# Moving the subtraction behind x_lo from VectorE to GpSimd in an FFT-free long convolution

## The chip, the cores and the metric

One core of a Trainium2 chip runs the kernel. The metric is device time in microseconds. TensorE does the matrix products, ScalarE and VectorE empty PSUM and prepare operands, GpSimd is a further engine that can do elementwise work on SBUF, and SyncE issues the transfers.

## The reference

Each of 64 channels of an image batch x (4 images, 256 x 256) is convolved with a two-dimensional filter that is the outer product of two one-dimensional filters of 256 taps. The filters come from two small networks with sine activations, times a decay.

```python
hx = _implicit_filter(z, Xw1, Xb1, Xw2, Xb2, Xw3, Xb3, Xwo, Xfreq, t, deltas)
hy = _implicit_filter(z, Yw1, Yb1, Yw2, Yb2, Yw3, Yb3, Ywo, Yfreq, t, deltas)
k = jnp.einsum('ijk,imk->ijmk', hx, hy)[0]
k = jnp.transpose(k, (2, 0, 1))
k_f = jnp.fft.rfft2(k, s=(fft_size, fft_size)) / fft_size
u_f = jnp.fft.rfft2(x.astype(jnp.float32), s=(fft_size, fft_size))
y = jnp.fft.irfft2(u_f * k_f, s=(fft_size, fft_size))[..., :L, :L]
out = y + x * bias[:, None, None]
```

## The kernel before

Since the filter is separable, the kernel multiplies each image by a 256 x 256 Toeplitz matrix along one axis (stage 1, into PSUM tensor `psz`) and then along the other (stage 2, into `psy`). The matrices are slices of the reversed filters, which are computed once at the start (L349 to L380), stored to DRAM and read back per channel as `t_stage`.

The loop goes over pairs: two images of one channel. `TURN` = 4 channels make an iteration, so `PAIRS` = 8 pairs (index `q`) per iteration and 16 iterations, 128 pairs in all. `KINDS = "DTDT"`: channels alternate between kind D, whose second stage takes the data as weights (`stage2_data`, four groups of matmuls, as in stage 1), and kind T, whose second stage takes the filter as weights (`stage2_filter`, 9 matmuls of 512 columns).

To keep fp32 precision with fast matmuls (type fp32r), each operand is split into a rounded part and the rest: `x_hi` is x rounded (ScalarE, L302), and `x_lo = x_raw - x_hi` (VectorE, L391). A product is then hi x hi, hi x lo and lo x hi (L223 to L225), and a small block in plain fp32 (L226). The same split is made for the result of stage 1 (`z_hi` on ScalarE, L311 and L313; `z_lo` on VectorE, L400 and L404) and for the filter (`t_hi` L296, `t_lo` L385).

Every engine has an order written out by hand, with semaphores between them. In body q of the loop:

- TensorE: `stage1(q + 1)`, then the second stage of q. `stage1` waits for `x_split`, and at even pairs also for `t_split` and `t_raw_done` (L231 to L236).
- ScalarE: at even q `split_t` for the next channel, then `evacuate(q + 1)` (z_hi, and z_raw for D), then `split_x(q + 2)` (x_hi).
- VectorE: at even q `split_t`, then `split_z(q + 1)` (two z_lo), then `split_x(q + 2)` (x_lo), then `finish_y(q)`: two `y_out` (L417 or L421), which add x times the bias and empty `psy`.
- SyncE: all transfers: waits for `y_done`, stores `y_out`, loads the next `x_raw` and `x_side`, and a `t_stage` at even q.
- GpSimd has no list of its own.

`x_hi` and `x_lo` have two buffers each (`q % 2`).

Of the kernel before, what the change touches and what calls it, by code (L numbers as in the profile page):

```python
# [8 lines left out]
F32 = mybir.dt.float32  # L9
F32R = mybir.dt.float32r  # L10
ALU = mybir.AluOpType
# [21 lines left out]
PAIRS = 2 * TURN  # L33
# [14 lines left out]
def build_program(nc, x, xt, networks, bias, decay, out, E, ORDER, S):  # L48
    C = x.shape[0]
    assert S == 2 * H and 2 * C == P and 2 * ORDER == P and C % TURN == 0  # L50
    ITERS = C // TURN
# [5 lines left out]
    with ExitStack() as ctx:  # L57
        def sb(name, shape, dt=F32):
            return ctx.enter_context(nc.sbuf_tensor(name, shape, dt))

        def sem(name):
            return ctx.enter_context(nc.semaphore(name))
# [19 lines left out]
        x_raw = sb("x_raw", [P, PAIRS, 2, 2, S])  # L82
        x_side = sb("x_side", [P, 2 * len(TURNED), 2, 2, S])
        y_out = sb("y_out", [P, PAIRS, 2, 2, S])
        x_hi = sb("x_hi", [P, 2, 2, S], F32R)
        x_lo = sb("x_lo", [P, 2, 2, S], F32R)
# [32 lines left out]
        x_hi_done = sem("x_hi_done")  # L119
        x_split = sem("x_split")  # L120
# [12 lines left out]
        def side_slot(q):  # L133
            return 2 * TURNED.index(q // 2) + q % 2

        block = ctx.enter_context(nc.Block())

        @block.sync
        def _(sp):
            def load_x(i, q):  # L140
                channel = TURN * i + q // 2
                src = x[bass.ds(channel, 1), q % 2, :, :].rearrange("o p e -> p (o e)")
                sp.dma_start(x_raw[:, q, :, :, :].rearrange("p a k j -> p (a k j)"), src).then_inc(x_landed[q], 16)

            def load_side(i, q):
                slot = side_slot(q)
                src = xt[bass.ds(len(TURNED) * i + slot // 2, 1), q % 2, :, :].rearrange("o p e -> p (o e)")
                dst = x_side[:, slot, :, :, :].rearrange("p h a r -> p (h a r)")
                sp.dma_start(dst, src).then_inc(side_landed[slot], 16)

            def store_y(i, q):
                channel = TURN * i + q // 2
                dst = out[bass.ds(channel, 1), q % 2, :, :].rearrange("o p e -> p (o e)")
                sp.dma_start(dst, y_out[:, q, :, :, :].rearrange("p a k j -> p (a k j)")).then_inc(y_stored[q], 16)

            def load_t(i, c):
                src = bass.AP(grev.tensor, (TURN * i + c) * GROW, [[1, P], [C * GROW, 2], [1, S]])
                sp.dma_start(t_stage[:, c, :, :], src).then_inc(t_landed[c], 16)

            sp.dma_start(nets[:, :], networks).then_inc(nets_landed, 16)  # L160
            sp.dma_start(decay_sb[:, :], decay).then_inc(tables_landed, 16)
            sp.dma_start(bias_bc[:, :], bias.partition_broadcast(P)).then_inc(tables_landed, 16)
            for q in range(PAIRS // 2):
                load_x(0, q)
            sp.wait_ge(rows_ready, 3)
            sp.dma_start(grev, grow[:, :]).then_inc(rows_stored, 16)
            sp.wait_ge(rows_stored, 16)
            first = bass.AP(grev.tensor, 0, [[1, P], [1, S]])
            sp.dma_start(t_stage[:, 0, 0, :], first).then_inc(t_first_landed, 16)
            second = bass.AP(grev.tensor, C * GROW, [[1, P], [1, S]])  # L170
            sp.dma_start(t_stage[:, 0, 1, :], second).then_inc(t_landed[0], 16)
            for c in range(1, TURN):
                load_t(0, c)
            for q in range(PAIRS // 2, PAIRS):
                load_x(0, q)
            for q in range(PAIRS):
                if q // 2 in TURNED:
                    load_side(0, q)

            def iteration(i, last):  # L180
                for q in range(PAIRS):
                    if q % 2 == 0 and not last:

                        sp.wait_ge(t_split, TURN * i + q // 2 + 1)
                        sp.wait_ge(t_raw_done, TURN * i + q // 2 + 1)
                        load_t(i + 1, q // 2)
                    sp.wait_ge(y_done, 2 * PAIRS * i + 2 * q + 2)
                    store_y(i, q)
                    if not last:
                        load_x(i + 1, q)  # L190
                        if q // 2 in TURNED:
                            load_side(i + 1, q)

            with sp.Fori(0, ITERS - 1) as i:
                iteration(i, False)
            iteration(ITERS - 1, True)
            for q in range(PAIRS):
                sp.wait_ge(y_stored[q], 16 * (ITERS + 1))
# [88 lines left out]
        def _(act):  # L287
# [37 lines left out]
            def iteration(i, last):  # L325
                for q in range(PAIRS):
                    if q % 2 == 0 and not (last and q // 2 + 1 >= TURN):
                        split_t(i, q // 2 + 1)
                    if not last or q + 1 < PAIRS:
                        evacuate(i, q + 1)  # L330
                    if not last or q + 2 < PAIRS:
                        split_x(i, q + 2)
# [2 lines left out]
                iteration(i, False)  # L335
            iteration(ITERS - 1, True)

        @block.vector
        def _(dve):
            nc.vector.memset(idle[:, :], 0.0).then_inc(idle_ready, 1)  # L340
# [41 lines left out]
            def split_t(i, c):  # L382
                dve.wait_ge(t_hi_done, TURN * i + c + 1)
                k = c % TURN
                nc.vector.tensor_tensor(t_lo[:, k, :, :], t_stage[:, k, :, :],  # L385
                                        t_hi[:, k, :, :].bitcast(F32), ALU.subtract).then_inc(t_split, 1)

            def split_x(i, pair):
                q = pair % PAIRS
                dve.wait_ge(x_hi_done, PAIRS * i + pair + 1)  # L390
                nc.vector.tensor_tensor(x_lo[:, q % 2, :, :], x_raw[:, q, :, 0, :],  # L391
                                        x_hi[:, q % 2, :, :].bitcast(F32), ALU.subtract).then_inc(x_split, 1)

            def split_z(i, pair):
                q = pair % PAIRS
                s = q % 2
                for a in range(2):
                    dve.wait_ge(z_hi_done, 2 * PAIRS * i + 2 * pair + a + 1)
                    if KINDS[q // 2] == "D":
                        nc.vector.tensor_tensor(z_lo[:, s, 0, a, :], backwards(psz[:, s, a, 0, :]),  # L400
                                                z_hi[:, s, 0, a, :].bitcast(F32),
                                                ALU.subtract).then_inc(z_lo_done, 1)
                    else:
                        nc.vector.tensor_tensor(z_lo[:, s, :, a, :], psz[:, s, a, :, :],  # L404
                                                z_hi[:, s, :, a, :].bitcast(F32),
                                                ALU.subtract).then_inc(z_lo_done, 1)

            def finish_y(i, q):
# [5 lines left out]
                for a in range(2):  # L414
# [5 lines left out]
                    else:  # L420
# [2 lines left out]
                                                       scalar=scale, in1=psy[:, s, a, :, :],  # L423
                                                       op0=ALU.mult, op1=ALU.add).then_inc(y_done, 1)

            split_x(0, 0)
            split_x(0, 1)
            dve.wait_ge(first_hi, 2)
            nc.vector.tensor_tensor(t_lo[:, 0, 0, :], t_stage[:, 0, 0, :], t_hi[:, 0, 0, :].bitcast(F32),
                                    ALU.subtract).then_inc(first_split, 1)  # L430
# [5 lines left out]
            def iteration(i, last):  # L436
                for q in range(PAIRS):
                    if q % 2 == 0 and not (last and q // 2 + 1 >= TURN):
                        split_t(i, q // 2 + 1)
                    if not last or q + 1 < PAIRS:  # L440
                        split_z(i, q + 1)
                    if not last or q + 2 < PAIRS:
                        split_x(i, q + 2)
                    finish_y(i, q)

            with dve.Fori(0, ITERS - 1) as i:
                iteration(i, False)
            iteration(ITERS - 1, True)


# [51 lines left out]
```

## Time and profile before

| | |
|---|---|
| median of 3 runs | 622.97 us (622.52 to 623.27) |
| the profiled execution: its time, its span | 622.44 us, 620.7 us |
| TensorE busy, matmuls | 609.5 us, 98% |
| VectorE busy | 440.9 us, 71% |
| ScalarE busy | 280.0 us, 45% |
| GpSimd busy | 0.2 us |
| DMA | 185.31 MB, 90.8% of 16 engines' span on the main queue |
| granted TensorE clock | 0.999 of full |

Busy time is the sum over an engine's instructions of one profiled execution. "PEld" is TensorE loading weights, which overlaps its matmuls ("PE"). A time line lists instructions with their start and duration; a value in brackets is the idle time ahead of one and what ended it. Neighbouring instructions of one kind are merged into a line with their count. The ends of matmuls are modelled, so durations of neighbours overlap; their starts are the better measure.

### The profile page before, as it was taken

To read this page: it belongs to the slowest core of one execution; us is meant where nothing else is said; L and a number is where in the kernel's file an instruction comes from. 1 tells how busy PE (TensorE), PEld (TensorE's weight loads), DVE (VectorE), ACT (ScalarE), POOL (GpSimd) and SP (SyncE) were. 2 spreads that over 40 slices of the span, in tenths; PEclk is the share of its full clock that TensorE was granted. 3 is DMA by queue.
4 is the path that set the end of the run, shared out by engine and by line. 5 is a ranking of instruction groups with operands and counts; after the bars stand their busy time and mean duration, and the time that the engine had idled before them with its cause. 6 is when DMAs were issued, how large, how long until landed. Compare 5 with 4: busy or idle time off the path is not lost.

```text
span 620.7 us, 13256 instructions
## 1 busy us (share of the span) xinstructions
PE 609.5 (98%) x4505; PEld 556.3 (90%) x4505; DVE 440.9 (71%) x745; ACT 280.0 (45%) x649; POOL 0.2 (0%) x4
## 2 busy tenths in 40 slices
PE   8999999999999999999999999999999999999997
PEld 3789999999999999999999999999999999999996
DVE  5377677677777677777677777777777777777775
ACT  2344444444444454454454454454454454454451
POOL 0000000000000000000000000000000000000000
PEclk9999999999999999999999999999999999999999
DMA  5899999999999999998999999999999999899933
GB/s 173 277 362 310 317 323 283 338 302 301 313 321 289 323 311 296 313 323 290 324 312 301 305 315 292 333 307 306 308 313 296 331 308 308 302 313 283 346 139 137
DMA packets 64089, 185.31 MB, mean 299 GB/s; under 512 B 6352, under 2 KB 22992, under 8 KB 64080
## 3 DMA queue, kind: packets, MB, share of 16 engines
q1 hardware_dynamic: 64080, 185.20, 90.8%
q8 instruction: 5, 0.08, 0.0%
q14 instruction: 4, 0.03, 0.0%
HBM read 117.87 MB, written 67.31 MB: 298 GB/s over the span
## 4 chain that ended last, share of the span: by engine, by line
PE 96%; DVE 1%; DMA 1%; issue 1%; ACT 0%; DVEq 0%
PE psz L226 18%; PE psz L223 12%; PE psz L224 10%; PE psz L225 10%; PE psy L226 9%; PE psy L261 7%; PE psy L263 7%; PE psy L262 7%; PE psy L223 5%; PE psy L224 5%; PE psy L225 5%; DMA t_stage<-filters_reversed 1%; PE psy L204 0%; DVE angle L352 0%; PE psz L217 0%
## 5 line engine op out<-in xcount | busy, mean ns | idle before, releaser
L226 PE MATMUL psz<-t_raw,x_raw 128*128 128x128 f32 x1024 | 196.6, 274 | 0.0
L223 PE MATMUL psz<-t_hi,x_hi 128*128 128x256 f32 x512 | 186.7, 365 | 4.3 <-issue 1.2
L226 PEld LDWEIGHTS psz<-t_raw,x_raw 128*128 128x128 f32 x1024 | 157.1, 189 | 0.0
L313 ACT CAST z_hi<-psz 128x512 fp32r<-128x512 f32 x128 | 75.0, 586 | 162.6 <-PE psz L226 162.6
L224 PE MATMUL psz<-t_lo,x_hi 128*128 128x256 f32 x512 | 143.8, 281 | 0.0
L225 PE MATMUL psz<-t_hi,x_lo 128*128 128x256 f32 x512 | 143.8, 281 | 0.0
L404 DVE TENSOR_TENSOR z_lo<-psz,z_hi 128x512 fp32r<-128x512 f32 x128 | 88.5, 691 | 69.1 <-ACT z_hi L313 69.1
L223 PEld LDWEIGHTS psz<-t_hi,x_hi 128*128 128x128 f32 x512 | 97.7, 191 | 27.9 <-issue 16.8
L400 DVE TENSOR_TENSOR z_lo<-psz,z_hi 128x256 fp32r<-128x256 f32 x128 | 54.3, 424 | 89.7 <-ACT z_hi L311 89.7
L310 ACT COPY z_raw<-psz 128x256 f32<-128x256 f32 x128 | 47.7, 372 | 154.7 <-PE psz L226 154.7
L226 PE MATMUL psy<-t_raw,z_raw 128*128 128x128 f32 x512 | 98.3, 274 | 0.0
L224 PEld LDWEIGHTS psz<-t_lo,x_hi 128*128 128x128 f32 x512 | 98.1, 192 | 0.0
L225 PEld LDWEIGHTS psz<-t_hi,x_lo 128*128 128x128 f32 x512 | 96.3, 188 | 0.0
L223 PE MATMUL psy<-t_hi,z_hi 128*128 128x256 f32 x256 | 93.2, 364 | 0.0
L391 DVE TENSOR_TENSOR x_lo<-x_raw,x_hi 128x512 fp32r<-128x512 f32 x128 | 87.8, 687 | 5.8
L421 DVE SCALAR_TENSOR_TENSOR y_out<-x_side,bias_bc,psy 128x512 f32<-128x512 f32 x128 | 89.7, 741 | 0.7 <-PE psy L263 0.5
L417 DVE SCALAR_TENSOR_TENSOR y_out<-x_raw,bias_bc,psy 128x512 f32<-128x512 f32 x128 | 89.5, 741 | 0.0
L261 PE MATMUL psy<-z_hi,t_hi 128*128 128x512 f32 x192 | 81.1, 422 | 0.0
L302 ACT CAST x_hi<-x_raw 128x512 fp32r<-128x512 f32 x128 | 80.2, 627 | 0.0
L226 PEld LDWEIGHTS psy<-t_raw,z_raw 128*128 128x128 f32 x512 | 78.4, 189 | 0.0
L263 PE MATMUL psy<-z_lo,t_hi 128*128 128x512 f32 x192 | 75.6, 394 | 0.0
L262 PE MATMUL psy<-z_hi,t_lo 128*128 128x512 f32 x192 | 74.9, 390 | 0.0
(39 smaller groups left out, 595.4 us busy)
## 6 DMA issues: line engine op xcount, KB each, us to landing
x_raw<-x_dram SPq DMA_DIRECT2D x128, 512.0 KB, 6.1
out_dram<-y_out SPq DMA_DIRECT2D x128, 512.0 KB, 4.3
x_side<-x_turned_dram SPq DMA_DIRECT2D x64, 512.0 KB, 6.7
t_stage<-filters_reversed SPq DMA_DIRECT2D x63, 256.0 KB, 6.8
nets<-networks SPq DMA_DIRECT2D x1, 258.0 KB, 2.7
t_stage<-filters_reversed SPq DMA_DIRECT2D x2, 128.0 KB, 3.7
filters_reversed<-grow SPq DMA_DIRECT2D x1, 192.0 KB, 1.9
decay_sb<-decay SPq DMA_DIRECT2D x1, 128.0 KB, 2.3
```

Source lines behind the costliest of these rows:

```text
L223: pe.matmul(ps, hi, t_hi[:, c, f, :], start=True, stop=False)
L224: pe.matmul(ps, hi, t_lo[:, c, f, :], start=False, stop=False)
L225: pe.matmul(ps, lo, t_hi[:, c, f, :], start=False, stop=False)
L226: return pe.matmul(ps[:, 0:H], raw, t_raw[:, c, f, :], start=False, stop=True)
L261: pe.matmul(ps, hi, z_hi[:, s, k, :, :], start=start, stop=False)
L262: pe.matmul(ps, lo, z_hi[:, s, k, :, :], start=False, stop=False)
L263: return pe.matmul(ps, hi, z_lo[:, s, k, :, :], start=False, stop=stop)
L302: nc.scalar.copy(x_hi[:, q % 2, :, :], x_raw[:, q, :, 0, :]).then_inc(x_hi_done, 1)
L391: nc.vector.tensor_tensor(x_lo[:, q % 2, :, :], x_raw[:, q, :, 0, :], x_hi[:, q % 2, :, :].bitcast(F32), ALU.subtract).then_inc(x_split, 1)
L404: nc.vector.tensor_tensor(z_lo[:, s, :, a, :], psz[:, s, a, :, :], z_hi[:, s, :, a, :].bitcast(F32), ALU.subtract).then_inc(z_lo_done, 1)
L417: nc.vector.scalar_tensor_tensor(out=y_out[:, q, a, :, :], in0=x_raw[:, q, a, :, :], scalar=scale, in1=backwards(psy[:, s, a, :, :]), op0= ...
L421: nc.vector.scalar_tensor_tensor(out=y_out[:, q, a, :, :], in0=x_side[:, side_slot(q), a, :, :], scalar=scale, in1=psy[:, s, a, :, :], op0 ...
```

## The change

x_lo is no longer computed in VectorE's list. GpSimd gets a program of its own with the same loop, which waits for the same x_hi and counts the same semaphore. The instruction, its operands and its buffers stay as they were; VectorE's list loses the two calls ahead of the loop and the one in it.

```diff
+        @block.gpsimd
+        def _(pool):
+            def split_x(i, pair):
+                q = pair % PAIRS
+                pool.wait_ge(x_hi_done, PAIRS * i + pair + 1)
+                nc.gpsimd.tensor_tensor(x_lo[:, q % 2, :, :], x_raw[:, q, :, 0, :],
+                                        x_hi[:, q % 2, :, :].bitcast(F32), ALU.subtract).then_inc(x_split, 1)
+
+            split_x(0, 0)
+            split_x(0, 1)
+
+            def iteration(i, last):
+                for q in range(PAIRS):
+                    if not last or q + 2 < PAIRS:
+                        split_x(i, q + 2)
+
+            with pool.Fori(0, ITERS - 1) as i:
+                iteration(i, False)
+            iteration(ITERS - 1, True)
+
         @block.vector
         def _(dve):
...
-            def split_x(i, pair):
-                q = pair % PAIRS
-                dve.wait_ge(x_hi_done, PAIRS * i + pair + 1)
-                nc.vector.tensor_tensor(x_lo[:, q % 2, :, :], x_raw[:, q, :, 0, :],
-                                        x_hi[:, q % 2, :, :].bitcast(F32), ALU.subtract).then_inc(x_split, 1)
...
-            split_x(0, 0)
-            split_x(0, 1)
             dve.wait_ge(first_hi, 2)
...
                         split_z(i, q + 1)
-                    if not last or q + 2 < PAIRS:
-                        split_x(i, q + 2)
                     finish_y(i, q)
```

## Rows read from the trace of the kernel before

**Rows 1.** Page, busy time of each engine, share of the span, instructions.
```profile
PE 609.5 (98%) x4505; PEld 556.3 (90%) x4505; DVE 440.9 (71%) x745; ACT 280.0 (45%) x649; POOL 0.2 (0%) x4
```

**Rows 2.** Page, the chain of work that ended last, by engine.
```profile
PE 96%; DVE 1%; DMA 1%; issue 1%; ACT 0%; DVEq 0%
```

**Rows 3.** Waits: who waited for whom, us in total, times, longest.
```profile
ACT z_hi L313 <- PE psz L226: 162.6, 128, 2.4
...
DVE z_lo L400 <- ACT z_hi L311: 89.7, 128, 1.6
DVE z_lo L404 <- ACT z_hi L313: 69.1, 128, 1.0
PEld psz L223 <- issue: 16.8, 31, 0.9
PEld psz L223 <- DVE x_lo L391: 10.6, 32, 0.3
```

**Rows 4.** Time line, TensorE's weight loads: start, duration, the instruction.
```profile
302.85 0.19 PEld L223 LDWEIGHTS psz<-t_hi,x_hi 128*128 128x128 f32 x1 [0.33 <-DVE x_lo L391]
...
307.56 0.19 PEld L223 LDWEIGHTS psz<-t_hi,x_hi 128*128 128x128 f32 x1
...
312.17 0.19 PEld L223 LDWEIGHTS psz<-t_hi,x_hi 128*128 128x128 f32 x1
...
316.90 0.19 PEld L223 LDWEIGHTS psz<-t_hi,x_hi 128*128 128x128 f32 x1 [0.51 <-issue]
...
321.47 0.19 PEld L223 LDWEIGHTS psz<-t_hi,x_hi 128*128 128x128 f32 x1 [0.33 <-DVE x_lo L391]
```

**Rows 5.** Time line, VectorE, the same stretch.
```profile
302.10 0.69 DVE L391 TENSOR_TENSOR x_lo<-x_raw,x_hi 128x512 fp32r<-128x512 f32 x1
...
304.03 0.68 DVE L385 TENSOR_TENSOR t_lo<-t_stage,t_hi 128x512 fp32r<-128x512 f32 x1
...
306.14 0.42 DVE L400 TENSOR_TENSOR z_lo<-psz,z_hi 128x256 fp32r<-128x256 f32 x1 [0.73 <-ACT z_hi L311]
306.66 0.69 DVE L391 TENSOR_TENSOR x_lo<-x_raw,x_hi 128x512 fp32r<-128x512 f32 x1
307.27 1.40 DVE L417 SCALAR_TENSOR_TENSOR y_out<-x_raw,bias_bc,psy 128x512 f32<-128x512 f32 x2
...
310.79 0.69 DVE L404 TENSOR_TENSOR z_lo<-psz,z_hi 128x512 fp32r<-128x512 f32 x1 [0.46 <-ACT z_hi L313]
311.39 0.68 DVE L391 TENSOR_TENSOR x_lo<-x_raw,x_hi 128x512 fp32r<-128x512 f32 x1
...
316.01 0.68 DVE L391 TENSOR_TENSOR x_lo<-x_raw,x_hi 128x512 fp32r<-128x512 f32 x1
...
320.72 0.69 DVE L391 TENSOR_TENSOR x_lo<-x_raw,x_hi 128x512 fp32r<-128x512 f32 x1
```

**Rows 6.** Time line, TensorE's matmuls around two starts of stage 1.
```profile
316.20 0.39 PE L262 MATMUL psy<-z_hi,t_lo 128*128 128x512 f32 x1
316.43 0.40 PE L263 MATMUL psy<-z_lo,t_hi 128*128 128x512 f32 x1
316.93 0.35 PE L223 MATMUL psz<-t_hi,x_hi 128*128 128x256 f32 x1
...
321.18 0.39 PE L263 MATMUL psy<-z_lo,t_hi 128*128 128x512 f32 x1
321.47 0.39 PE L223 MATMUL psz<-t_hi,x_hi 128*128 128x256 f32 x1
```

**Rows 7.** Groups by line and form, VectorE; then the range of x_lo's starts.
```profile
L391 DVE TENSOR_TENSOR x_lo<-x_raw,x_hi 128x512 fp32r<-128x512 f32 x128 | 87.8, 687 | 5.8
...
L429 DVE TENSOR_TENSOR t_lo<-t_stage,t_hi 128x256 fp32r<-128x256 f32 x1 | 0.4, 426 | 4.9 <-ACT t_raw L319 4.9
...
L391 DVE TENSOR_TENSOR x_lo<-x_raw,x_hi x128: 680/683/694, 14.1 to 609.3; 128x512 fp32r<-128x512 f32 x128
```

**Rows 8.** Time line of ScalarE's x_hi; then its groups for two sizes.
```profile
305.99 0.63 ACT L302 CAST x_hi<-x_raw 128x512 fp32r<-128x512 f32 x1
...
310.65 0.62 ACT L302 CAST x_hi<-x_raw 128x512 fp32r<-128x512 f32 x1
...
315.26 0.62 ACT L302 CAST x_hi<-x_raw 128x512 fp32r<-128x512 f32 x1
...
320.06 0.63 ACT L302 CAST x_hi<-x_raw 128x512 fp32r<-128x512 f32 x1
...
L302 ACT CAST x_hi<-x_raw 128x512 fp32r<-128x512 f32 x128 | 80.2, 627 | 0.0
...
L318 ACT CAST t_hi<-t_stage 128x256 fp32r<-128x256 f32 x1 | 0.4, 404 | 5.3 <-DMA t_stage<-filters_reversed 5.3
```

**Rows 9.** Groups by line, GpSimd: two of its four instructions.
```profile
L455 POOL MEMSET const-bfloat16-1.0<- 128x1 bf16 x1 | 0.1, 101 | 0.0
...
L455 POOL MEMSET const-float32-0.0<- 128x1 f32 x1 | 0.1, 98 | 0.2 <-issue 0.2
```

**Rows 10.** Time line, the first product of stage 1.
```profile
20.85 0.35 PE L223 MATMUL psz<-t_hi,x_hi 128*128 128x256 f32 x1 [0.45 <-DVE t_lo L429]
```

**Rows 11.** Busy time by stretch: from, to, length; each engine; clock, DMA share, GB/s.
```profile
6.00:8.00 2.00, 1.44 (x12) 0.62 (x11) 1.25 (x7) 0.51 (x2) 0.00 (x0) 1.00 0.96 376
8.00:10.00 2.00, 1.47 (x7) 0.49 (x5) 1.82 (x11) 0.28 (x2) 0.00 (x0) 1.00 1.00 412
```

## The prediction

> **What bounds the kernel now.** I read five views in this order. The busy table [rows 1] shows TensorE at 98% and GpSimd at nothing. The chain of work that ended last [rows 2] is 96% TensorE, so at first sight VectorE, at 71%, is nobody's limit and what it does should not matter. The table of waits [rows 3] has a small entry that says otherwise: TensorE's weight loads of the first stage (L223) waited 32 times for x_lo from L391, and 31 times for "issue". ScalarE waits only for TensorE, VectorE only for ScalarE; neither is late through its own load. So the question is how close the first product of each pair sits to its x_lo.
>
> I answer it in the time lines of one stretch of four pairs, which recurs every 18.6 us. By TensorE's weight loads [rows 4] the first stage of a pair starts at 302.85, 307.56, 312.17, 316.90 and 321.47 us, and I call the four stretches between them bodies a, b, c, d: 4.71, 4.61, 4.73 and 4.57 us, together 18.62. Body a holds first stage of a D pair, then a D second stage; b holds T first, D second; c holds T and T; d holds D and T. x_lo of the next pair ends (start plus duration, in VectorE's time line [rows 5]) at 307.35, 312.07, 316.69 and 321.41, and for the body before at 302.79. So the first weight load follows the end of x_lo by 0.21 us after a (307.35 to 307.56) and after c (316.69 to 316.90), and by 0.06 after d and before a. The difference has a reason in the code: at an even pair, stage1 passes three waits (L231, L235, L236), at an odd one a single wait. After b x_lo ends 0.10 before TensorE needs it.
>
> What TensorE could do without x_lo shows in its own last instructions [rows 6]: after c the last matmul starts at 316.43, and these follow each other by 0.23, so it was free at 316.66 and started at 316.93: 0.27 waited. After d it is 321.18 + 0.23 = 321.41 against 321.47: 0.06. Body a, which has the same products as b, is 0.10 longer (4.71 against 4.61); I take b as TensorE's own pace, since x_lo is early there. TensorE is 98% busy and nevertheless x_lo is on its path, or within 0.1 us of it, in every one of the four bodies.
>
> The loop that closes each body is therefore: first stage of pair q+1 on TensorE, ScalarE empties PSUM and then casts x_hi of pair q+2, x_lo of q+2, first stage of q+2. The second stage of pair q (2.1 to 2.3 us) is the only cover, and it is used up.
>
> **The change part by part.**
>
> *Removed from VectorE:* 128 instructions of 687 ns, 87.8 us [rows 7]. VectorE falls from 440.9 to some 353 us. By itself this is worth nearly nothing, because VectorE is idle until z_hi before every z_lo [rows 3]. It takes one small delay away: in b and c x_hi ends at 311.27 and 315.88 [rows 8], but x_lo starts at 311.39 and 316.01, since z_lo is ahead of it in VectorE's list. In a and d it follows x_hi by 0.03 (320.69 to 320.72). y_out comes up to 0.6 us earlier, and its store with it; nobody waits for either, as no wait on a transfer is in the table beyond the start.
>
> *Added on GpSimd:* 128 tensor_tensor instructions of two fp32 inputs of 512 elements a partition. GpSimd has nothing else queued behind them (four memsets at the start, [rows 9]), no DMA is issued from it, and SyncE's queue is not touched. The waits are the same in number: x_hi_done is now waited for by GpSimd and x_split is counted by it. Behind a waiting x_lo no other GpSimd work is queued; who waits for it is TensorE, with the whole of its list.
>
> *What the instruction costs there* the trace does not show. Its nearest rows: the same subtraction on VectorE, 687 ns for 512 elements and 426 for 256 [rows 7], that is 261 ns for each 256 and 165 fixed; and ScalarE, with one input, 627 for 512 and 404 for 256 [rows 8], that is 223 and 181 fixed. My assumption is that GpSimd takes its two inputs one after the other, where VectorE takes them together. Then at VectorE's pace it is 4 x 261 + 165 = 1.21 us; at ScalarE's pace and with the 0.10 us of GpSimd's own one-element memset [rows 9] as the fixed part, 4 x 223 + 100 = 0.99; as two whole VectorE instructions, 2 x 687 = 1.37. A floor for another assumption, that it takes both together, is the 0.687 of VectorE itself. I take 1.21, since the operation and its two-input form are VectorE's row. Hand-offs to and from the new engine I leave at VectorE's 0.03 and 0.06, with up to 0.09 more as the upper bound (twice as long).
>
> The Trainium skill, "GPSIMD Engine Reference", section 3.1, gives 4497 ns for a 2048-element fp32 tensor_tensor add against 2293 on VectorE, and about 2.6 cycles per element at 1.2 GHz because both inputs share one read port. No row of GpSimd here is of that kind. As an estimate from that page, the ratio 1.96 would make x_lo 1.35 us and the sum below 699, the cycles 1.11 us and 669.
>
> *The sum.* With T for the duration on GpSimd, each body is the distance from its start to the end of x_hi, 0.03, T, and the hand-off to TensorE. x_hi ends at [rows 8] 306.62, 311.27, 315.88, 320.69, so 3.77, 3.71, 3.71 and 3.79 after the starts.
> a: 3.77 + 0.03 + T + 0.21 = 4.01 + T. b: 3.71 + 0.03 + T + 0.06 = 3.80 + T. c: 3.71 + 0.03 + T + 0.21 = 3.95 + T. d: 3.79 + 0.03 + T + 0.06 = 3.88 + T. Together 15.64 + 4T, as long as T is large enough that x_lo comes last in each. With VectorE's 0.69 the formula gives 4.70, 4.64 and 4.57 for a, c, d against 4.71, 4.73 and 4.57 read, so it is fit to be used. (c is long by the 0.1 behind z_lo; b is TensorE's own 4.61.)
> T = 1.21 gives 15.64 + 4.84 = 20.48, which is 1.86 more for four pairs. 126 of the 128 x_lo lie in the loop, 31.5 groups of four: 1.86 x 31.5 = 58.6 us. The other two are early: on VectorE they start at 14.1 [rows 7], and TensorE's first product at 20.85 waits for the filter [rows 10]; even 2 x 1.37 after 14.1 leaves 4 us for a cold first instruction. So they cost nothing; that cover is the filter's way through DRAM.
> The profiled execution took 622.44 us (span 620.65): 622.4 + 58.6 = 681.0. The median of the runs, 622.97, is 0.5 above it, so I forecast **681.5 us**.
> Bounds: T = 0.99 gives 19.60, +0.98, +31, 654. T = 1.37 gives 21.12, +2.50, +79, 702, and with 0.09 more for hand-offs in each body (126 x 0.09 = 11), 713; I round up to 716, since ends read to 0.01 us enter 126 times.
>
> *Clock.* TensorE will stand idle 0.4 to 0.7 us in each body and be some 89% busy (18.2 of 20.5). In the stretches from 6 to 10 us it was busy 1.44 and 1.47 of 2.00 us and the granted clock stayed at 1.00 [rows 11], the level of 2.4 GHz. I count nothing for it.
>
> **The rivals.**
>
> *Not slower: GpSimd streams both inputs at once.* The place is x_lo between x_hi and TensorE. The point of decision: with b held at TensorE's 4.61, 11.84 + 3T + 4.61 equals 18.62 at T = 0.72. At 0.69 the bodies sum to 18.52, 0.10 less, 3 us off: 620. For it: ScalarE does 512 elements in 0.63 us with one input, and 0.72 is only 0.09 above that. Against: nothing in the trace makes an engine's second input free except on VectorE. Chance 0.03 for faster and 0.01 for a T so near to 0.72 that nothing is seen.
>
> *The two engines keep each other from SBUF.* In a and d z_lo ends at 306.56 [rows 5], x_hi at 306.62, and the first y_out, no longer behind x_lo, can start at 306.56 as its product is there. If y_out (741 ns) held what GpSimd needs, x_lo would start 0.65 late; in b and c, 0.18 late behind z_lo (ends 311.48, x_hi at 311.27), or 0.92 if y_out goes first too. That is 1.66 to 3.14 more for four pairs, 52 to 99 us: 734 to 780. For it: in the trace no GpSimd instruction runs beside one of VectorE, so nothing excludes it. Against: z_lo and y_out read one operand from PSUM. The one VectorE instruction with two SBUF tensors left in the loop is t_lo, and it starts at 304.03, 1.2 into body a, when x_lo of that body is 2.6 us away. Chance 0.07.
> The Trainium skill, "SBUF — State Buffer", section "Who interferes with whom", says that a VectorE instruction with two SBUF inputs and a GpSimd one that reads SBUF exclude each other, and one with at most one SBUF input does not. By that rule only t_lo could collide, and the sum stays.
>
> *GpSimd is much slower.* If writing rounded fp32 values were a third pass, T = 6 x 261 + 165 = 1.73, the group 22.56, +124: 747. For it: x_lo is written in a rounded type, and no row shows what that costs outside VectorE and ScalarE. Chance 0.08.
>
> *The change does not do what it says.* The wait and the count are the same and no other place makes x_lo, so the only form of this is that cover hides the longer x_lo. Rows 4 to 6 leave at most 0.1 us of cover, after b. I give it nothing of its own beyond the 0.01 above.
>
> **How the numbers follow.** Forecast case (T from 0.99 to 1.37, hand-offs as bounded) 0.81; between 0.72 and 0.99 nothing of weight; kept from SBUF 0.07; much slower 0.08; not slower 0.04. The range is the forecast case's, 654 to 716, and leaves out the 0.19 of the rest. About 0.2% is what a measurement of this kernel can tell from no change. Slower 0.96, same 0.01, faster 0.03.
>
> **What would show it.** In the profile after: x_lo on GpSimd x128 with a mean of about 1.21 us, and GpSimd busy about 155 us; VectorE about 353 us. The table of waits with TensorE's L223 waiting for GpSimd's x_lo (or "issue" behind it) in nearly every pair, and bodies of 5.22, 5.01, 5.16 and 5.09 us. On the chain x_lo, x_hi and the evacuations appear beside TensorE. z_lo 691 and 424 ns, y_out 741 ns unchanged, or the exclusion is real. The formula is wrong if the bodies are not 15.64 + 4T with T as measured; the forecast is wrong if T is not near 1.21, if VectorE's instructions stretch, or if the granted clock falls below 1.00.

## The result

The changed kernel took 695.75 us (median; 695.73 to 695.96) against 622.75 us for the kernel before, run beside it: ratio 1.117, 95% interval 1.115 to 1.119. It is 73.0 us slower. The forecast was 681.5 with a range of 654 to 716.

The page of the kernel after, busy time of each engine, the chain by engine, and the costliest group:

```profile
PE 626.9 (90%) x4505; PEld 560.0 (81%) x4505; DVE 372.8 (54%) x617; ACT 280.0 (40%) x649; POOL 163.9 (24%) x132
...
issue 72%; POOL 21%; PE 3%; DVE 1%; ACT 1%; POOLq 1%; DVEq 0%
...
L343 POOL TENSOR_TENSOR x_lo<-x_raw,x_hi 128x512 fp32r<-128x512 f32 x128 | 163.7, 1280 | 519.1 <-ACT x_hi L302 519.1
```

TensorE falls from 98% [rows 1] to 90% of a longer span, and x_lo takes 1280 ns where VectorE took 687 [rows 7]. The chain is no longer TensorE's [rows 2]: most of it is "issue", time for which that view has no releaser, so it doesn't add up to an explanation. The waits of the kernel after do (who waited for whom, us in total, times, longest):

```profile
POOL x_lo L343 <- ACT x_hi L302: 519.1, 127, 13.4
...
PE psz L223 <- POOL x_lo L343: 59.9, 126, 0.7
PEld psz L223 <- issue: 52.0, 61, 1.1
PEld psz L223 <- POOL x_lo L343: 45.5, 66, 1.0
DVE y_out L431 <- PE psy L226: 24.6, 88, 0.4
```

TensorE's weight loads now wait 66 times for x_lo and 61 times for "issue", 127 times in 128 pairs, where it was 32 and 31 before [rows 3]; its first matmul waits for x_lo 126 times. GpSimd itself waits 127 times for x_hi, 519 us in all: it is far from full, and all the same every pair waits for it. Three time lines of the kernel after show what [rows 4], [rows 5] and [rows 8] did before. TensorE's first weight load of stage 1, over the four bodies:

```profile
337.82 0.19 PEld L223 LDWEIGHTS psz<-t_hi,x_hi 128*128 128x128 f32 x1 [0.96 <-POOL x_lo L343]
...
343.19 0.19 PEld L223 LDWEIGHTS psz<-t_hi,x_hi 128*128 128x128 f32 x1 [0.68 <-issue]
...
348.33 0.19 PEld L223 LDWEIGHTS psz<-t_hi,x_hi 128*128 128x128 f32 x1 [0.42 <-POOL x_lo L343]
...
353.62 0.19 PEld L223 LDWEIGHTS psz<-t_hi,x_hi 128*128 128x128 f32 x1 [1.05 <-issue]
...
358.82 0.19 PEld L223 LDWEIGHTS psz<-t_hi,x_hi 128*128 128x128 f32 x1 [0.96 <-POOL x_lo L343]
```

GpSimd's x_lo in bodies a and b, and below it ScalarE's x_hi:

```profile
341.67 1.27 POOL L343 TENSOR_TENSOR x_lo<-x_raw,x_hi 128x512 fp32r<-128x512 f32 x1 [3.90 <-ACT x_hi L302]
346.99 1.28 POOL L343 TENSOR_TENSOR x_lo<-x_raw,x_hi 128x512 fp32r<-128x512 f32 x1 [4.04 <-ACT x_hi L302]
```

```profile
340.96 0.63 ACT L302 CAST x_hi<-x_raw 128x512 fp32r<-128x512 f32 x1
...
346.29 0.62 ACT L302 CAST x_hi<-x_raw 128x512 fp32r<-128x512 f32 x1
```

Bodies a, b, c and d are 5.37, 5.14, 5.29 and 5.20 us (before 4.71, 4.61, 4.73 and 4.57), together 21.00 against 18.62: 2.38 us for four pairs, or 75 us over 31.5 groups, near the 73.0 measured. x_hi ends at 341.59 and 346.91, and x_lo starts 0.08 us later both times; on VectorE this was 0.03. x_lo ends at 342.94 and 348.27, and the weight load follows after 0.25 (even pair) and 0.06 us (odd pair). What VectorE does beside x_lo hardly changes: z_lo takes 692 and 425 ns (before 691 and 424), y_out 743 and 748 (before 741). Its t_lo, the one instruction left there with two SBUF inputs in the loop, keeps 685 ns and starts shortly after an x_lo has ended (336.49 + 1.28 = 337.77). GpSimd, then VectorE:

```profile
336.49 1.28 POOL L343 TENSOR_TENSOR x_lo<-x_raw,x_hi 128x512 fp32r<-128x512 f32 x1 [4.07 <-ACT x_hi L302]
```

```profile
337.99 0.69 DVE L405 TENSOR_TENSOR t_lo<-t_stage,t_hi 128x512 fp32r<-128x512 f32 x1
```

### The profile page after: what moved, and what is told of

It is laid out like the page before. It is cut to its first block, busy times and chain, and to the rows that moved or that the text cites. A ratio compares the mean times of both kernels' runs of the same rounds, so it can differ in the third digit from the quotient of the medians.

```text
span 693.9 us, 13289 instructions
## 1 busy us (share of the span) xinstructions
PE 626.9 (90%) x4505; PEld 560.0 (81%) x4505; DVE 372.8 (54%) x617; ACT 280.0 (40%) x649; POOL 163.9 (24%) x132
## 4 chain that ended last, share of the span: by engine, by line
issue 72%; POOL 21%; PE 3%; DVE 1%; ACT 1%; POOLq 1%; DVEq 0%
POOL x_lo L343 21%; PE psz L226 1%; PE psz L223 1%; POOLq L342 0%; ACT x_hi L302 0%; PE psz L224 0%; PE psz L225 0%; PE psy L204 0%; DVE angle L372 0%; PE psz L217 0%; PE psy L263 0%; PE psy L261 0%; PE psy L262 0%; POOLq L57 0%; DVE nearly L389 0%
## 5 line engine op out<-in xcount | busy, mean ns | idle before, releaser
L343 POOL TENSOR_TENSOR x_lo<-x_raw,x_hi 128x512 fp32r<-128x512 f32 x128 | 163.7, 1280 | 519.1 <-ACT x_hi L302 519.1
L431 DVE SCALAR_TENSOR_TENSOR y_out<-x_raw,bias_bc,psy 128x512 f32<-128x512 f32 x128 | 95.7, 748 | 25.8 <-PE psy L226 24.6
L435 DVE SCALAR_TENSOR_TENSOR y_out<-x_side,bias_bc,psy 128x512 f32<-128x512 f32 x128 | 95.1, 743 | 14.0 <-PE psy L263 10.4
```

The lines of the kernel that those rows point to most:

```text
L343: nc.gpsimd.tensor_tensor(x_lo[:, q % 2, :, :], x_raw[:, q, :, 0, :], x_hi[:, q % 2, :, :].bitcast(F32), ALU.subtract).then_inc(x_split, 1)
L431: nc.vector.scalar_tensor_tensor(out=y_out[:, q, a, :, :], in0=x_raw[:, q, a, :, :], scalar=scale, in1=backwards(psy[:, s, a, :, :]), op0= ...
L435: nc.vector.scalar_tensor_tensor(out=y_out[:, q, a, :, :], in0=x_side[:, side_slot(q), a, :, :], scalar=scale, in1=psy[:, s, a, :, :], op0 ...
```

## The experiments

The theory to be tested is that of the prediction: a body lasts from its start to the end of x_hi, plus the length of x_lo, plus hand-offs, so the cost is x_lo's length on a closed loop and nothing about GpSimd as such. The rivals are that a second engine itself costs (hand-offs, or two engines at SBUF), and that VectorE had room. All ratios are against the kernel before.

**e1: VectorE made as slow as GpSimd.** The kernel before, with x_lo made twice, the first time into a tile `x_spare` that nobody reads.

```diff
                 dve.wait_ge(x_hi_done, PAIRS * i + pair + 1)
+                nc.vector.tensor_tensor(x_spare[:, q % 2, :, :], x_raw[:, q, :, 0, :],
+                                        x_hi[:, q % 2, :, :].bitcast(F32), ALU.subtract)
                 nc.vector.tensor_tensor(x_lo[:, q % 2, :, :], x_raw[:, q, :, 0, :],
```

> x_lo stays on VectorE but is made twice, first into a spare tile, so it takes about 0.61 + 0.69 = 1.29 us instead of 0.69, close to GpSimd's 1.28. Theory 'length on the path' (a body is the time to the end of x_hi, plus the length of x_lo, plus hand-offs): four bodies 15.64 + 4 x 1.29 + 0.2 (x_lo behind z_lo in two of them) = 21.0 us, +2.4 x 31.5 = +75, about 697 us, as slow as the kernel with GpSimd. Rival 'the second engine itself' (hand-offs to GpSimd or both engines at SBUF together cost most of the 73 us): no second engine here, so clearly under 680 us. Rival 'VectorE had room' (71% busy): within 5 us of 622.8.

Measured: 697.04 us, ratio 1.119 (1.117 to 1.121). The pair of instructions in VectorE's time line of e1:

```profile
336.98 0.69 DVE L392 TENSOR_TENSOR x_spare<-x_raw,x_hi 128x512 fp32r<-128x512 f32 x1
337.59 0.68 DVE L394 TENSOR_TENSOR x_lo<-x_raw,x_hi 128x512 fp32r<-128x512 f32 x1
```

From 336.98 to 338.27 is 1.29 us. TensorE's waits in e1 are almost those of the kernel after:

```profile
PE psz L224 <- DVE x_lo L394: 61.0, 126, 0.7
PEld psz L224 <- issue: 52.6, 61, 1.1
PEld psz L224 <- DVE x_lo L394: 46.1, 66, 1.0
```

With no work of the loop on GpSimd, VectorE at this length costs 74.2 us, against 73.0 for GpSimd with 1.28. The length is the cause of most of it. The near equality of the two hides a small part that is GpSimd's own: its start is 0.08 us behind x_hi, VectorE's 0.03, but VectorE's x_lo also stands behind z_lo in two bodies of four. "VectorE had room" falls too: its 71% did not stop 0.60 us more per pair from costing 0.59 (74.2 over 126).

**e2: the waits at even pairs, on the changed kernel.**

```diff
-                pe.wait_ge(x_split, PAIRS * i + pair + 1)
                 if first:
                     pe.wait_ge(first_split, 1)
                 elif q % 2 == 0:
                     pe.wait_ge(t_split, TURN * i + pair // 2 + 1)
                     pe.wait_ge(t_raw_done, TURN * i + pair // 2 + 1)
+                pe.wait_ge(x_split, PAIRS * i + pair + 1)
```

> x_lo on GpSimd; in stage1 the wait for x_split is moved behind the two waits for the filter. Theory 'waits are passed one after the other': the 0.21 to 0.25 us from the end of x_lo to the first weight load at even pairs becomes about 0.08, 0.15 less in two of four bodies, 0.30 x 31.5 = 9.5 us less, 686 us. Rival 'the extra 0.15 belongs to even pairs for another reason' (filter not ready, loop): unchanged, 695.8 us.

Measured: 686.72 us, 9.0 less than the changed kernel. TensorE's waits in e2: the "issue" entry falls from 52.0 us to 2.0 and x_lo is named in its place.

```profile
PEld psz L223 <- POOL x_lo L343: 84.8, 123, 1.0
PE psz L223 <- POOL x_lo L343: 48.5, 126, 0.6
```

So 9.0 us over 63 even pairs, 0.14 us of the 0.21 to 0.25 each, were two already fulfilled waits passed after x_lo's, in the order of the list, and the profile had put them down to "issue".

**e8: the same edit on the kernel before.**

> The kernel before with one edit: in stage1 the wait for x_split stands behind the two waits for the filter. Theory 'waits are passed one after the other': the 0.21 us from the end of x_lo to the weight load at even pairs becomes 0.06; of these 0.15, body a can use 0.10 (TensorE's own work is next) and c 0.15, 0.25 x 31.5 = 8 us less, 615 us. Rival 'at even pairs something else takes the time': 622.8 us.

Measured: 615.73 us, ratio 0.989 (0.987 to 0.991), 7.1 us less. The same term, in the kernel before, where part of it lay beside TensorE's own work. The 31 waits for "issue" in [rows 3] were of this kind: in e8 one is left, and x_lo is named 61 times.

```profile
PEld psz L223 <- DVE x_lo L391: 20.7, 61, 0.4
```

**e3 and e4: x_hi earlier, with x_lo on GpSimd and on VectorE.** When ScalarE begins body q, the evacuation of q is behind it, so the first stage of q has read its buffers and x_hi of q + 2, which uses the same ones, can be written at once.

```diff
 # ScalarE, e3 and e4
+                    if not last or q + 2 < PAIRS:
+                        split_x(i, q + 2)
                     if not last or q + 1 < PAIRS:
                         evacuate(i, q + 1)
-                    if not last or q + 2 < PAIRS:
-                        split_x(i, q + 2)
 # VectorE, e4 only (x_lo stands in VectorE's list)
+                    if not last or q + 2 < PAIRS:
+                        split_x(i, q + 2)
                     if not last or q + 1 < PAIRS:
                         split_z(i, q + 1)
-                    if not last or q + 2 < PAIRS:
-                        split_x(i, q + 2)
```

> x_lo on GpSimd, and ScalarE makes x_hi of pair q+2 ahead of the evacuation of pair q+1 instead of behind it. Theory 'length on the path': x_hi is then ready over 2 us earlier, 1.28 us of x_lo are hidden, TensorE is bound by its own work: it waited 0.10, 0, 0.27 and 0.06 us in the four bodies of the kernel before, 0.43 x 31.5 = 13.5 us less than 622.8, about 609 us. Rival 'GpSimd disturbs the others' (SBUF sharing, VectorE's instructions stretched): x_lo is hidden but the time stays above 623 us. Rival 'transfers are next': between 609 and 623, with waits for x_raw in the profile.

> x_lo on VectorE as in the kernel before, with x_hi ahead of the evacuation on ScalarE and x_lo ahead of z_lo on VectorE. Theory 'length on the path': as e3, about 609 us, since once x_lo is early its engine and its length no longer matter. Rival 'GpSimd relieves VectorE': e3 is faster than this one by more than 0.2%, as here x_lo's 88 us stand in VectorE's list ahead of z_lo.

Measured: e3 605.32 us, ratio 0.972 (0.970 to 0.973); e4 605.06 us, ratio 0.972 (0.970 to 0.974). Both beat both kernels, by 17.5 us and 90 us. They differ by 0.04%, so e3 gains nothing from the lighter VectorE: once x_lo is early, its engine is of no account. The engines in e3:

```profile
PE 596.9 (99%) x4504; PEld 561.2 (93%) x4505; DVE 392.8 (65%) x617; ACT 280.1 (46%) x649; POOL 164.7 (27%) x132
```

No wait of TensorE for x_lo is left in e3's table. Both are 4 us faster than expected. The last matmul of a filter stage and the first ones of stage 1 in e3, from TensorE's time line:

```profile
308.23 0.40 PE L263 MATMUL psy<-z_lo,t_hi 128*128 128x512 f32 x1
308.46 0.28 PE L223 MATMUL psz<-t_hi,x_hi 128*128 128x256 f32 x1
308.58 0.28 PE L224 MATMUL psz<-t_lo,x_hi 128*128 128x256 f32 x1
...
312.62 0.39 PE L263 MATMUL psy<-z_lo,t_hi 128*128 128x512 f32 x1
312.85 0.28 PE L223 MATMUL psz<-t_hi,x_hi 128*128 128x256 f32 x1
```

They follow at 0.23 us, and body d is 312.85 - 308.46 = 4.39 us. I had taken 4.51 (4.57 less the 0.06 waited, [rows 6]) for TensorE's own pace; 0.12 x 31.5 is 3.8 us, the missing 4. Part of it is the weights: in e3 they are loaded beside the last matmul of the stage before, 0.23 us ahead of the first one of stage 1, and the second follows that after 0.12 us. In the kernel before, the load was 0.03 ahead (316.90 and 316.93, [rows 4] and [rows 6]) and the second matmul followed after 0.19. The weight load of e3, then the second matmul of the kernel before:

```profile
308.23 0.19 PEld L223 LDWEIGHTS psz<-t_hi,x_hi 128*128 128x128 f32 x1
```

```profile
317.12 0.28 PE L224 MATMUL psz<-t_lo,x_hi 128*128 128x256 f32 x1
```

So a wait fulfilled just in time costs here more than the idle time that shows ahead of the weight load. One group of VectorE in e4, where GpSimd does nothing in the loop, for the comparison with the kernel after:

```profile
L417 DVE SCALAR_TENSOR_TENSOR y_out<-x_raw,bias_bc,psy 128x512 f32<-128x512 f32 x128 | 95.7, 748 | 25.8 <-PE psy L226 25.5
```

**e7: e3 with x_lo made twice on GpSimd.** The edit of e1, on GpSimd's list of e3.

> As e3 (x_hi ahead of the evacuation, x_lo on GpSimd), but GpSimd makes x_lo twice, first into a spare tile: 2.56 us instead of 1.28. In e3 x_lo ends 3.0 to 4.0 us before TensorE needs it. Theory 'only what lies on the path counts': the extra 1.28 us are inside that room, 605 us as e3, within 2 us, though GpSimd is twice as busy (330 us); t_lo on VectorE is stretched more than in e3. Rival 'GpSimd's work costs by its amount': the 73 us of the change scaled, over 620 us.

Measured: 605.89 us, 0.57 more than e3, with GpSimd busy 351.8 us. 1.28 us more per pair cost next to nothing here; in e1, 0.6 us more cost 74. In this kernel the position in the list decides, not the amount. One thing that I expected did not come: t_lo is stretched no more than in e3 (mean 1000 ns in both). It is the second x_lo that pays, with a mean of 1505 ns. GpSimd, then VectorE in e7:

```profile
314.45 1.74 POOL L346 TENSOR_TENSOR x_lo<-x_raw,x_hi 128x512 fp32r<-128x512 f32 x1
```

```profile
315.06 0.42 DVE L417 TENSOR_TENSOR z_lo<-psz,z_hi 128x256 fp32r<-128x256 f32 x1
```

z_lo, with one input in PSUM, runs in the middle of x_lo and keeps its 0.42 us.

**e5: do the two engines exclude each other?** The changed kernel, with VectorE's t_lo moved behind z_lo. In e3 there was a sign of it: t_lo, alone at 685 ns, had a mean of 1000. Its time line there, VectorE and then GpSimd:

```profile
313.71 1.16 DVE L405 TENSOR_TENSOR t_lo<-t_stage,t_hi 128x512 fp32r<-128x512 f32 x1
```

```profile
313.04 1.28 POOL L343 TENSOR_TENSOR x_lo<-x_raw,x_hi 128x512 fp32r<-128x512 f32 x1 [3.98 <-ACT x_hi L302]
```

x_lo runs to 314.32, t_lo to 314.87, 0.55 later, where t_lo alone takes 0.69. The edit of e5 puts the pair on the path:

```diff
                 for q in range(PAIRS):
-                    if q % 2 == 0 and not (last and q // 2 + 1 >= TURN):
-                        split_t(i, q // 2 + 1)
                     if not last or q + 1 < PAIRS:
                         split_z(i, q + 1)
+                    if q % 2 == 0 and not (last and q // 2 + 1 >= TURN):
+                        split_t(i, q // 2 + 1)
```

> x_lo on GpSimd in the chain, as in the changed kernel; VectorE makes t_lo (two SBUF inputs, 0.69 us) behind z_lo instead of ahead of it, so that it starts close to the start of x_lo in two of four bodies. Theory 'the two exclude each other while both read two SBUF tensors': in body a t_lo starts some 0.2 us ahead, x_lo is held until t_lo ends and shows a duration of about 1.6 instead of 1.28; in c either may be first. +0.35 to +0.95 per four bodies, 707 to 725 us, and t_lo is longer than 0.69 where x_lo was first. Rival 'they share freely': 695.8 us, x_lo 1.28 and t_lo 0.69 throughout.

Measured: 718.62 us, ratio 1.154 (1.152 to 1.156), 22.9 more than the changed kernel. The time lines of e5, GpSimd, then VectorE:

```profile
331.04 1.60 POOL L343 TENSOR_TENSOR x_lo<-x_raw,x_hi 128x512 fp32r<-128x512 f32 x1 [3.91 <-ACT x_hi L302]
...
341.80 1.27 POOL L343 TENSOR_TENSOR x_lo<-x_raw,x_hi 128x512 fp32r<-128x512 f32 x1 [3.86 <-ACT x_hi L302]
```

```profile
330.82 0.68 DVE L405 TENSOR_TENSOR t_lo<-t_stage,t_hi 128x512 fp32r<-128x512 f32 x1
...
341.84 1.77 DVE L405 TENSOR_TENSOR t_lo<-t_stage,t_hi 128x512 fp32r<-128x512 f32 x1
```

Where t_lo started first (330.82), x_lo took 1.60; where x_lo started first by 0.04 us, t_lo took 1.77. Whoever is first keeps its own time, and the other is held until it ends. The hold is not quite whole: x_lo started 0.46 us before t_lo's end (331.50) and took 0.32 more than its 1.28; t_lo started 1.23 before x_lo's end (343.07) and took 1.08 more than its 0.69. Both get back about 0.14 us, as if their first 0.14 could pass while they are held. The size was within what I expected, but half of its way was not: in body c the cost came through t_lo, which TensorE also needs at the next pair, and not through x_lo. e5's waits name it:

```profile
PE psz L223 <- POOL x_lo L343: 50.8, 96, 1.1
...
PEld psz L223 <- DVE t_lo L405: 43.3, 30, 1.5
PE psz L223 <- DVE t_lo L405: 30.6, 30, 1.0
```

**e6: half of x_lo on each engine.** GpSimd's part is shown against the kernel after, VectorE's against the kernel before; TensorE waits for both semaphores.

```diff
 # GpSimd, against the kernel after
-                nc.gpsimd.tensor_tensor(x_lo[:, q % 2, :, :], x_raw[:, q, :, 0, :],
-                                        x_hi[:, q % 2, :, :].bitcast(F32), ALU.subtract).then_inc(x_split, 1)
+                nc.gpsimd.tensor_tensor(x_lo[:, q % 2, 0, :], x_raw[:, q, 0, 0, :],
+                                        x_hi[:, q % 2, 0, :].bitcast(F32), ALU.subtract).then_inc(x_split, 1)
 # VectorE, against the kernel before
-                nc.vector.tensor_tensor(x_lo[:, q % 2, :, :], x_raw[:, q, :, 0, :],
-                                        x_hi[:, q % 2, :, :].bitcast(F32), ALU.subtract).then_inc(x_split, 1)
+                nc.vector.tensor_tensor(x_lo[:, q % 2, 1, :], x_raw[:, q, 1, 0, :],
+                                        x_hi[:, q % 2, 1, :].bitcast(F32), ALU.subtract).then_inc(x_split_dve, 1)
```

> x_lo in the chain, the first 256 elements on GpSimd and the other 256 on VectorE at the same time, with a semaphore each. Rival 'they share freely': about 0.70 us for GpSimd's half, VectorE's 0.42 beside it, four bodies 15.64 + 4 x 0.75 + one more wait of 0.06 each = 18.9, about +8, 631 us. Theory 'they exclude each other': the halves run one after the other, 0.42 + 0.6, about 1.05 us from the end of x_hi, four bodies 15.64 + 4 x 1.05 + 0.24 = 20.1, +46, about 669 us, and GpSimd's half shows over 1.0 us.

Measured: 665.63 us, ratio 1.069 (1.067 to 1.071). e6's time lines, GpSimd, then VectorE:

```profile
337.19 0.74 POOL L345 TENSOR_TENSOR x_lo<-x_raw,x_hi 128x256 fp32r<-128x256 f32 x1 [4.18 <-ACT x_hi L304]
342.38 0.98 POOL L345 TENSOR_TENSOR x_lo<-x_raw,x_hi 128x256 fp32r<-128x256 f32 x1 [4.45 <-ACT x_hi L304]
```

```profile
337.24 0.98 DVE L413 TENSOR_TENSOR x_lo<-x_raw,x_hi 128x256 fp32r<-128x256 f32 x1
...
342.34 0.43 DVE L413 TENSOR_TENSOR x_lo<-x_raw,x_hi 128x256 fp32r<-128x256 f32 x1
```

The halves run one after the other: 0.74 then VectorE's stretched to 0.98, or 0.43 then GpSimd's stretched to 0.98. The time that each half loses is again 0.14 us less than what was left of the other. Sharing the work out between these two engines is slower than leaving it on VectorE (by 43 us), mostly because both halves read two SBUF tensors and run in turn. Without that there would be no gain either: GpSimd's half alone takes 0.74 us, and the whole x_lo takes 0.69 on VectorE. The 128x256 form also gives GpSimd's cost from two sizes: 0.74 for 256 and 1.28 for 512 elements, so 0.54 for each 256 and 0.20 fixed.

## Why the prediction came out as it did

- **What bounds the kernel.** Right. e1 shows that x_lo's length is on the path almost in full, 0.59 of 0.60 us per pair, under a TensorE that is 98% busy.
- **The formula, 15.64 + 4T for four bodies.** Right in form. The four bodies after were 5.37, 5.14, 5.29 and 5.20 us; the formula with T = 1.28 gives 5.29, 5.08, 5.23 and 5.16. The rest, 0.04 to 0.08 per body, is the next point but one.
- **T = 1.21 us: this is the term that missed most.** "VectorE's pace, one input after the other" gave 4 x 261 + 165 ns. e6 puts GpSimd at 540 per 256 elements of both inputs, where I had 522, and 200 fixed, where I had 165. 0.07 x 4 x 31.5 = 8.8 us of the 14.3 us between forecast and result. The upper bound from two whole VectorE instructions, 1.37, held. That the size came out so near rests on the assumption that GpSimd takes its inputs in turn, and that part was not tested: 540 against VectorE's 261 ns is what it would give, but no run has GpSimd with one input.
- **Hand-offs left at VectorE's.** Also low: 0.08 instead of 0.03 from x_hi to x_lo, 0.05 x 126 = 6.3 us. With both terms mended the sum is 681.5 + 8.8 + 6.3 = 696.6, against 695.75. This was inside the bound that I had given (0.09), but I had taken its lower end as the value.
- **The waits at even pairs.** Right, and shown by e2 and e8.
- **VectorE about 353 us.** Wrong: 372.8. I subtracted x_lo's 87.8 from a busy time in which neighbours overlap; the two y_out groups, no longer back to back, went from 179.2 us to 190.8 at an almost equal mean, which is 11.6 of the 19.7 us. It cost nothing.
- **The chain of waits.** I expected x_hi and the evacuations on it; it says "issue 72%". It has ScalarE at 1%. The table of waits and the time lines carried the reading, the chain didn't.
- **The rivals.** "Not slower" falls with T = 1.28 against a break-even of 0.72. "Much slower" falls by the same number. "Excluded from SBUF" is false for z_lo and y_out beside x_lo: y_out has the same 748 ns in e4, where GpSimd does nothing, and z_lo keeps 0.42 us within an x_lo in e7. It is true for t_lo, which in the changed kernel keeps 685 ns only since it does not meet x_lo. The prediction measured from t_lo only to the next x_lo, 2.6 us later; the near one is the x_lo that came before, and t_lo misses its end by 0.22 us (337.77 to 337.99, above). That they did not collide was luck as far as the prediction goes. The Trainium skill, "SBUF — State Buffer", section "Who interferes with whom", has just this division, two SBUF inputs or at most one, and that the first to issue fully blocks the other; e5 and e6 agree (1.60 and 1.77 us, 0.98 us), but for the 0.14 us that the held one gets back.
- **The clock.** Right: the granted clock was 1.00 in every stretch from 20 to 690 us, with TensorE 90% busy.

The Trainium skill's two figures ("GPSIMD Engine Reference", section 3.1) had given 1.11 and 1.35 us as estimates; the measured 1.28 is between them, 1.86 times VectorE's time.

## What to carry to other kernels

Ask of a moved instruction not how busy its old and new engines are, but how long before its reader it ends: here 71% busy VectorE had no room and a twice as long x_lo was free once its input was made earlier. When the time line shows a producer ending just before its consumer, first look for something ahead of it that could change places (here ScalarE's x_hi and the evacuation, 17.5 us), then for the order of the consumer's waits (7.1 us; the two were not tried together), and move work to a slower engine last. Before VectorE and GpSimd are run side by side, count the SBUF tensors that each instruction reads.

## What the runs showed of the hardware

- GpSimd, fp32 subtraction of two SBUF tensors: 740 ns for 128x256, 1280 for 128x512, nearly the same at the start with little beside it (two in 2.50 us from 13.88) as in the loop.
- Two already fulfilled waits behind a late one cost TensorE 0.15 us (0.21 against 0.06), 9.0 us over the changed kernel; ahead of it they cost nothing visible.
- VectorE and GpSimd, each with two SBUF inputs, run in turn, and the order of start decides, even at 0.04 us. The one that is held takes its own time plus what was left of the other, less 0.14 us: 0.12 to 0.16 in every such meeting in the time lines of e3, e5, e6 and e7.
- The first matmul of stage 1 starts 0.23 us behind the last of a filter stage when its operands are early (e3), and the second follows 0.12 us later; after a wait fulfilled just in time (kernel before) the second follows after 0.19.
